# AdaLN-FFN block: the mixing weights' row scale moves from the weights to the mixed rows, and the start of the program is put in another order

## The diff under test

The diagonal matrices and the products with them are gone, and with them the load of the mixing weights in their first layout. The high and low parts are made straight from the transposed weights as loaded, times `y`. The row scales, spread over a row by four transposes (`norm_rows`), are copied to `dnrow`; VectorE multiplies each mixed bank by them into `ctf` in SBUF (`mixed`), ScalarE takes the high part from there, and the low parts of mixes 1 to 3 go from VectorE to GpSimd. The mixes alternate between banks 0, 1 and 4, 5, and a mix waits for the bank's multiply two mixes back. The first mix now runs ahead of and around the sums of squares, in two halves by columns; the square of the weights moves from ScalarE to GpSimd; the product with `a2` moves behind the first bank of the second mix.

```diff
@@ -109,6 +109,8 @@
               (2, 4, "act", "act"),
               (3, 0, "dve", "pool"), (3, 1, "act", "act"), (3, 2, "dve", "pool"), (3, 3, "dve", "pool"),
               (3, 4, "act", "act")]
+
+    LOW_MIXED_ON_POOL = (1, 2, 3)
...
                 ptl = sb("ptl", [P, 2, TPB, QP], F32R, inner)
         pth = [pth0, xh[:, 1].rearrange("p c n -> p (c n)").rearrange("p (k q) -> p k q", k=TPB)]
         maxima = downT.rearrange("p i d -> p (i d)").bitcast(F32)
+        dnrow = upT.rearrange("p c i -> p (c i)").bitcast(F32)[:, 0:B * D].rearrange("p (b o) -> p b o", b=B)
...
-        MIX_BANK = (6, 4)
+        SUM_BANK, ROW_BANK = 6, 7
+
+        def mix_bank(n, c):
+            return 4 * (n % 2) + c
+
         AMAX_BANK, HMAX_BANK, WARM_BANK = 1, 5, 7
         rrow = wvf[:, 0:B, :]
...
@@ -325,6 +333,12 @@
         hq_ready = {e: sem(f"hq_ready_{e}") for e in ("dve", "act", "pool")}
         yT_ps, yT_ready, stored = sem("yT_ps"), sem("yT_ready"), sem("stored")
+        def low_of_mixed(n, c):
+
+            on_pool = n in LOW_MIXED_ON_POOL
+            earlier = sum((m in LOW_MIXED_ON_POOL) == on_pool for m in range(n))
+            return ctl_pool if on_pool else ctl_dve, DC * earlier + c + 1
+
...
             sp.dma_start(wlT, two_tiles(mix_wT)).then_inc(ld_mixT, 16)
-            for c in range(DC):
-                sp.dma_start(xn[:, 0, c, half(0)], x_rows(0, c)[:, half(0)]).then_inc(ld_x0[0][c], 16)
-            sp.dma_start(wl[:], mix_w.rearrange("a (c p) n z -> p (a c) (n z)", p=P)).then_inc(ld_mix, 16)
+            for k in range(2):
+                s = slice(k * D, (k + 1) * D)
+                sp.dma_start(xn[:, 0, :, s], x[0].rearrange("(c p q) f -> p c (q f)", p=P, q=NQ)[:, :, s]).then_inc(
+                    ld_x0a[k], 16)
             sp.dma_start(wfT, two_tiles(l0_wT)).then_inc(ld_wf, 16)
             sp.dma_start(a1[:], two_tiles(l0_a1)).then_inc(ld_a1, 16)
             sp.dma_start(a2[:], two_tiles(l0_a2)).then_inc(ld_a2, 16)
             for c in range(DC):
-                sp.dma_start(xn[:, 0, c, half(1)], x_rows(0, c)[:, half(1)]).then_inc(ld_x0[1][c], 16)
+                sp.dma_start(xn[:, 0, c, half(1)], x_rows(0, c)[:, half(1)]).then_inc(ld_x0b[c], 16)
             for c in range(DC):
                 sp.dma_start(xn[:, 1, c, :], x_rows(1, c)).then_inc(ld_x1[c], 16)
...
-            def row_norms():
-                act.wait_ge(ld_mixT, 16)
-                act.activation(flat(wsq), flat(wlT), ACT.Square).then_inc(wsq_ready, 1)
-                act.wait_ge(s2_ready, 1)
-                act.activation(col("rt", 0, 4), col("s2", 0, 4), ACT.Sqrt).then_inc(rt_ready, 1)
-
-            def x0_hi(h, cs=range(DC)):
-                for c in cs:
-                    act.wait_ge(ld_x0[h][c], 16)
-                    copy(xh[:, 0, c, half(h)], xn[:, 0, c, half(h)], xh_ready)
+            def x0a_hi(k):
+                s = slice(k * D, (k + 1) * D)
+                act.wait_ge(ld_x0a[k], 16)
+                copy(xh[:, 0, :, s], xn[:, 0, :, s], xh_ready)
+
+            def x0b_hi(c):
+                act.wait_ge(ld_x0b[c], 16)
+                copy(xh[:, 0, c, half(1)], xn[:, 0, c, half(1)], xh_ready)
             def x1_hi(c):
                 act.wait_ge(ld_x1[c], 16)
@@ -444,15 +457,15 @@
             def mixT_hi(b):
                 act.wait_ge(ld_cols, 16)
+                act.wait_ge(ld_mixT, 16)
                 for i in range(DC):
-                    act.wait_ge(wT_ps, b * DC + i + 1)
-                    act.activation(wTh[:, b, i, :], ps[:, MIX_BANK[b] + i, 0:D], ACT.Copy,
+                    act.activation(wTh[:, b, i, :], wlT[:, i, :], ACT.Copy,
                                    scale=ycol[:, b * DC + i:b * DC + i + 1]).then_inc(wTh_ready, 1)
             def mixed_hi(n, cs=range(DC)):
                 for c in cs:
-                    act.wait_ge(ct_ps, n * DC + c + 1)
-                    copy(cth[:, n % 2, c, :], ps[:, c, :], cth_ready)
+                    act.wait_ge(ct_ready, n * DC + c + 1)
+                    copy(cth[:, n % 2, c, :], ctf[:, c, :], cth_ready)
             def layer0_out(n):
                 for c in range(DC):
@@ -463,16 +476,20 @@
                     act.wait_ge(x1T_ready, n * DC + c + 1)
                     copy(x1h[:, n // 2, c, half(n)], x1T[:, n, c, :], x1h_ready)
-            row_norms()
-            x0_hi(0)
             mixT_hi(0)
-            x0_hi(1, [0])
+            for k in range(2):
+                x0a_hi(k)
+            mixT_hi(1)
+            x0b_hi(0)
+            act.wait_ge(s2_ready, 1)
+            act.activation(col("rt", 0, 4), col("s2", 0, 4), ACT.Sqrt).then_inc(rt_ready, 1)
+            x0b_hi(1)
+            act.activation(col("junk"), ones[:, 0:1], ACT.Tanh)
             act.wait_ge(wa1T_ps, 1)
             copy(wa1T[:], blocks(2), wa1T_ready)
-            x0_hi(1, [1])
-            act.activation(col("junk"), ones[:, 0:1], ACT.Tanh)
+            act.wait_ge(dnrow_ps, 1)
+            copy(flat(dnrow), ps[:, ROW_BANK, :], dnrow_ready)
             mixed_hi(0)
-            mixT_hi(1)
             x1_hi(0)
             act.wait_ge(m_ps, 1)
             copy(mh[:], blocks(3), mh_ready)
...
+            def mixT_lo(b):
+                for i in range(DC):
+                    dve.wait_ge(wTh_ready, b * DC + i + 1)
+                    dve.scalar_tensor_tensor(out=wTl[:, b, i, :], in0=wlT[:, i, :],
+                                             scalar=ycol[:, b * DC + i:b * DC + i + 1], in1=wTh[:, b, i, :].bitcast(F32),
+                                             op0=ALU.mult, op1=ALU.subtract).then_inc(wTl_ready, 1)
+
+            mixT_lo(0)
+            for k in range(2):
+                s = slice(k * D, (k + 1) * D)
+                dve.wait_ge(xh_ready, k + 1)
+                low(xl[:, 0, :, s], xn[:, 0, :, s], xh[:, 0, :, s], xl_dve)
+            mixT_lo(1)
+
             dve.wait_ge(ss_ps, 1)
-            dve.tensor_scalar(col("s2", 0, 4), ps[:, 1, 0:4], MIX_SCALE * MIX_SCALE, 1e-8, ALU.mult,
+            dve.tensor_scalar(col("s2", 0, 4), ps[:, SUM_BANK, 0:4], MIX_SCALE * MIX_SCALE, 1e-8, ALU.mult,
                               ALU.add).then_inc(s2_ready, 1)
             dve.wait_ge(rt_ready, 1)
             link(dve.reciprocal(col("r0", 0, 4), col("rt", 0, 4)))
...
             dve.scalar_tensor_tensor(out=col("dn", 0, 4), in0=col("t0", 0, 4), scalar=1.5 * MIX_SCALE,
                                      in1=col("r0", 0, 4), op0=ALU.add, op1=ALU.mult).then_inc(dn_ready, 1)
-            dve.wait_ge(dn_ready, 1)
-
-            def row_scales(b):
-                for o in range(DC):
-                    dve.tensor_scalar(diag[:, b, o, :], ident[:], col("dn", o * B + b), None,
-                                      ALU.mult).then_inc(diag_ready, 1)
-
-            dve.wait_ge(ident_ready, 1)
-            row_scales(0)
-            for c in range(DC):
-                dve.wait_ge(xh_ready, c + 1)
-                low(xl[:, 0, c, half(0)], xn[:, 0, c, half(0)], xh[:, 0, c, half(0)], xl_dve)
-
-            def mixT_lo(b):
-                for i in range(DC):
-                    dve.wait_ge(wTh_ready, b * DC + i + 1)
-                    dve.scalar_tensor_tensor(out=wTl[:, b, i, :], in0=ps[:, MIX_BANK[b] + i, 0:D],
-                                             scalar=ycol[:, b * DC + i:b * DC + i + 1], in1=wTh[:, b, i, :].bitcast(F32),
-                                             op0=ALU.mult, op1=ALU.subtract).then_inc(wTl_ready, 1)
-
-            mixT_lo(0)
-            row_scales(1)
-
-            def mixed_lo(n, cs=range(DC)):
+
+            def mixed(n, cs=range(DC)):
                 for c in cs:
+                    if n >= 1:
+                        done, count = low_of_mixed(n - 1, c)
+                        dve.wait_ge(done, count)
+                        dve.wait_ge(cth_ready, (n - 1) * DC + c + 1)
+                    dve.wait_ge(ct_ps, n * DC + c + 1)
+                    dve.tensor_tensor(ctf[:, c, :].rearrange("p (k o) -> p k o", k=2),
+                                      ps[:, mix_bank(n, c), :].rearrange("p (k o) -> p k o", k=2),
+                                      dnrow[:, n // 2, :].unsqueeze(1).broadcast_to([P, 2, D]),
+                                      ALU.mult).then_inc(ct_ready, 1)
+
+            def mixed_lo(n):
+                for c in range(DC):
                     dve.wait_ge(cth_ready, n * DC + c + 1)
-                    low(ctl[:, n % 2, c, :], ps[:, c, :], cth[:, n % 2, c, :], ctl_ready)
-
+                    low(ctl[:, n % 2, c, :], ctf[:, c, :], cth[:, n % 2, c, :], ctl_dve)
+
+            dve.wait_ge(dnrow_ready, 1)
+            mixed(0)
             def layer0_add(n):
                 dve.wait_ge(ld_xT[n], 16)
                 for c in range(DC):
@@ -679,12 +702,11 @@
                                              op1=ALU.add, accum_out=col("xs", n * DC + c)).then_inc(x1T_ready, 1)
             mixed_lo(0)
-            mixT_lo(1)
             dve.wait_ge(mh_ready, 1)
```

(134 more changed lines are left out.)

## The program it belongs to

```python
# x (2,1024,256), cond (2,256); layer 0
w = scale * weight[:, :, :, 0] * y[:, None, :]            # (b, o, i)
dnorm = rsqrt(sum(w * w, axis=2, keepdims=True) + 1e-08)  # one number for each b and o: the row scale
w = w * dnorm
E = x.reshape(b, in_f, img_size)
m = einsum('boi,bil->bol', w, E).reshape(b, img_size, out_f)
h = m @ l0_w @ l0_aux1 @ l0_aux2                          # the kernel multiplies the three weights first
x = x + tanh(h + l0_bias)
# layer 1: X2 = x, X1 = cond broadcast
A = softmax(Q2 K2^T * s) - alpha * softmax(Q1 K1^T * s)
x = x + quantised_ffn(A @ (concat(X1, X2) @ Wv + bv))     # silu(gate) * up, down, with fake quantisation
```

## Where the time went without the edit

| what | value |
|---|---|
| median of 3 runs | 218.24 us |
| profiled execution, its own time | 218.03 us |
| its span | 216.2 us |
| PE busy | 206.8 us (96%) |
| DVE busy | 162.1 us (75%) |
| ACT busy | 115.7 us (53%) |
| POOL busy | 99.1 us (46%) |
| share of PE in the chain that ended last | 75% |

### Profiler output for the unedited kernel

How to read it: one execution, slowest core, us unless ns; L and a number is a source line. 1 busy time by engine, 2 the same in 40 slices (tenths; PEclk the granted TensorE clock), 3 DMA queues, 4 the chain that set the end, 5 groups by cost and what they waited for, 6 DMA issues and landing times.

```text
span 216.2 us, 3749 instructions
## 1 busy us (share of the span) xinstructions
PE 206.8 (96%) x1433; PEld 172.1 (80%) x1433; DVE 162.1 (75%) x335; ACT 115.7 (53%) x191; POOL 99.1 (46%) x111
## 2 busy tenths in 40 slices
PE   6999999999999999999999999999999899998894
PEld 3799888799999999999999999999999544433221
DVE  1555577987679478697785966958678788988995
ACT  3486645651247545182361732906418779875960
POOL 1046605422003517069196582783862044772780
PEclk9999999999999999999999999999999999999998
DMA  6999401910000000000000000000000000000027
GB/s 171 376 395 368 150 0 52 328 50 0 3 0 0 3 0 0 3 2 0 3 0 0 3 2 0 3 0 3 0 0 3 2 0 0 2 3 0 0 97 291
DMA packets 9121, 12.50 MB, mean 58 GB/s; under 512 B 784, under 2 KB 6160, under 8 KB 9104
## 3 DMA queue, kind: packets, MB, share of 16 engines
q1 hardware_dynamic: 8960, 12.26, 16.4%
q10 hardware_dynamic: 144, 0.01, 0.0%
HBM read 10.17 MB, written 2.10 MB: 57 GB/s over the span
## 4 chain that ended last, share of the span: by engine, by line
PE 75%; DVE 17%; ACT 3%; DMA 1%; issue 1%; DVEq 0%; ACTq 0%
PE ps L1107 53%; PE ps L1431 9%; DVE hi L980 3%; PE ps L1268 2%; PE ps L1091 2%; DVE x1T L970 2%; PE ps L1320 2%; DVE hmax L932 2%; DMA x1T<-in_mix_turned 1%; DVE downT L778 1%; PE ps L1148 1%; PE ps L1233 1%; PE ps L1142 1%; PE ps L1239 1%; PE ps L1172 1%
## 5 line engine op out<-in xcount | busy, mean ns | idle before, releaser
L512 ACT ACTIVATE prob<-prob 128x512 f32<-128x512 f32 x32 | 19.8, 620 | 35.5 <-DVE prob L801 35.5
L1107 PE MATMUL ps<-xh,x1h 128*128 128x256 f32 x128 | 37.2, 290 | 0.0
L1055 POOL TENSOR_TENSOR ptl<-prob,pth 128x512 fp32r<-128x512 f32 x16 | 20.3, 1293 | 36.6 <-ACT pth L428 36.6
L1107 PE MATMUL ps<-xh,x1l 128*128 128x256 f32 x128 | 36.2, 282 | 0.0
L1107 PE MATMUL ps<-xl,x1h 128*128 128x256 f32 x128 | 36.1, 282 | 0.0
L1107 PE MATMUL ps<-vh,ptl 128*128 128x258 f32 x112 | 31.6, 283 | 0.0
L778 DVE TENSOR_REDUCE downT<-ps 128x256 f32<-128x1024 f32 x16 | 19.5, 1217 | 12.2 <-PE ps L1107 12.2
L1055 POOL TENSOR_TENSOR ptl<-prob,xh 128x512 fp32r<-128x512 f32 x13 | 16.5, 1292 | 17.8 <-ACT xh L428 17.8
L1107 PEld LDWEIGHTS ps<-xh,x1h 128*128 128x128 f32 x128 | 24.4, 191 | 0.2
L1107 PEld LDWEIGHTS ps<-xl,x1h 128*128 128x128 f32 x128 | 24.4, 191 | 0.1
L1107 PEld LDWEIGHTS ps<-xh,x1l 128*128 128x128 f32 x128 | 24.4, 191 | 0.0
(11 more groups left out here) (222 smaller groups left out, 576.9 us busy)
## 6 DMA issues: line engine op xcount, KB each, us to landing
xTs<-in_x_turned SPq DMA_DIRECT2D x4, 512.0 KB, 8.6
result<-x1T SPq DMA_DIRECT2D x7, 256.0 KB, 2.1
xn<-in_x SPq DMA_DIRECT2D x4, 256.0 KB, 5.0
xn<-in_x SPq DMA_DIRECT2D x2, 512.0 KB, 6.7
wdn<-in_L_ffn_w_down SPq DMA_DIRECT2D x1, 704.0 KB, 7.4
wgn<-in_L_ffn_w_gate SPq DMA_DIRECT2D x1, 640.0 KB, 4.4
wun<-in_L_ffn_w_up SPq DMA_DIRECT2D x1, 640.0 KB, 5.3
a<-in_L_ffn_aux_weight SPq DMA_DIRECT2D x2, 256.0 KB, 5.3
```

The costliest lines, as they stand in the source:

```text
L512: act.activation(prob[:, 2 * k:2 * k + 2, :], prob[:, 2 * k:2 * k + 2, :], ACT.Exp, scale=ATT_SCALE).then_inc(p_ready, 1)
L1055: pool.tensor_tensor(ptl[:, g % 2, 2 * k:2 * k + 2, :], prob[:, 2 * k:2 * k + 2, :], pth[g % 2][:, 2 * k:2 * k + 2, :].bitcast(F32), ALU.s ...
L1107: last = pe.matmul(dst, a, b, start=(n == 0), stop=(n == len(passes) - 1))
```

## Forecast, written ahead of the run

TensorE, almost without gaps, was taken as the bound, its early lead lost at the third mix. 218.24 us before + 0.9 at the first query + 0.3 beside the bias sums = 219.4 us, range 217.0 to 221.0.

## Timing with the edit

The edit cost 2.8% of the run time.

The changed kernel takes 224.03 us (median of 4 runs, 223.7 to 224.84) against 218.21 us before: ratio 1.028, 95% interval 1.0253 to 1.0308. The forecast was 219.4 us, between 217.0 and 221.0; the sign was right, the size was not. The profiled execution is the longest of the four, 224.84 us with a span of 223.0, 6.8 more than the span before.

What follows compares the result with a forecast made beforehand.

Steps and rivals of the forecast that it cites:

- the sign: Whole kernel: slower, 219.4 us against 218.24; chance 0.44 for slower by over 0.5%, 0.31 for within 0.5%.
- The lead of 1.7 us at the first projection: TensorE up to the first projection: 4.61 us of products gone, about 2 us wait and 0.9 us transposes added.
- The lead ends at the third mix: Third mix: begins behind GpSimd's last low part of x, put at 20.5 to 22.9 us, no earlier than before.
- The way to a faster kernel that the forecast held open: Third mix keeps the 1.7 us lead as ScalarE rounds x early: 217.4 us; chance 0.25 for faster by over 0.5%.
- The last low part is what the first query waits for, 0.9 us late: First query: last mix's multiply, high part and GpSimd's two low parts end at 39.6 us against 38.7.
- The hold: Beside the bias sums: VectorE's SBUF-only operations wait out GpSimd's running low parts, up to 1 us, 0.3 counted.
- the attention behind follows and the shift stays: Attention behind the first query: follows TensorE, so the delay of 0.9 + 0.3 us carries to the end.

## Review

### Why the prediction was right on the sign and wrong on the size

**The lead of 1.7 us at the first projection: right in its total.** The forecast took 4.6 us of products out of TensorE's way and gave back a wait for operands and four transposes. The first projection starts at 18.43 us against 20.00, a lead of 1.6. Two things that this sum left out pull opposite ways, so part of the agreement is luck: the products for the sums of squares took 0.95 us instead of 1.87, and TensorE waited 0.5 us ahead of the transposes and 0.3 us ahead of the first projection. The transposes took 0.66 us, not 0.9.

**The lead ends at the third mix: right.** It was put down to GpSimd's last low part of x, which was forecast for 20.5 to 22.9 us, no earlier than before. It ran from 20.57 to 22.93 us (its end was 22.79 before); the third mix starts at 23.04 us (22.89 before), after 1.6 us without work. Nothing of the saving is left behind this point, in the kernel with the low parts back on VectorE as well, where the same wait is 1.6 us. The way to a faster kernel that the forecast held open, the third mix keeping its lead, did not come about.

**The last low part is what the first query waits for, 0.9 us late: wrong.** From the start of the last mix's multiply to the end of its low parts it took the 3.9 us of the forecast, 37.66 to 41.57 us. But the multiply began 2.0 us later than the low parts that stood in its place before (35.70), because the bias sums ahead of it (VectorE's products of a weight tile with a bias row, each summed) were held. And the product of the first query's scalar, a small TensorE product of sums over the bias vectors, which stands ahead of the query in TensorE's order, started at 42.43 us only, for VectorE's small sums that feed it were later still. The prediction followed the new GpSimd operations to their own reader, and counted almost nothing for the other VectorE operations beside them.

**The hold: the mechanism was right, the term was mis-sized.** The prediction saw that a VectorE operation on SBUF waits out a running GpSimd operation, gave it up to 1 us beside the bias sums and counted 0.3. The bias sums lost 1.8 us (0.82 and 0.97 us for the first two), and the two small additions ahead of the scalar lost another 2.06 us, 2.55 instead of 0.49, which the sum did not have at all. With what the third mix was late by, 0.15 us, they give the 4.0 us between 38.42 and 42.43. Not all of the last 2.06 us would come back if the two additions alone were freed: the last low parts end at 41.57 us and the query's first pass began at 42.88, so by these rows the estimate is 1.3 us at most. In the Trainium skill, the page "SBUF — State Buffer", section "Who interferes with whom", says that VectorE and GpSimd share one pair of SBUF ports, that whichever begins first has it for the whole instruction, and that a VectorE instruction with two SBUF inputs contends with a GpSimd instruction that reads SBUF while one with at most one such input, outside the two-port modes, does not. This case's traces agree: 1.23 and 1.39 us instead of 0.41 for a sum over two SBUF tiles, and no hold for the small sums once they read PSUM, 0.94 us for four. The two additions that were held, 2.55 us, read one tensor from SBUF beside a scalar for each partition, so here the number of tensors alone did not tell whether an operation is held.

**TensorE's clock: not in the sum.** The prediction said that the attention behind follows and the shift stays. But the wait of 4.4 us was followed by a granted clock of 0.50, the 1.2 GHz level of its two (2.4 the other), until about 48.5 us, and 36 passes that took 7.11 us took 9.71: 2.6 us. With 18 products in that wait and nothing else changed the same passes took 7.09 us, at a clock of 1.00 and 221.91 us in all. The Trainium skill, "TensorE: Matmul & The Clock Gate", section "What's actually happening", has the same two levels, 1.2 and 2.4 GHz, and says that activity releases the lower one; the trace agrees: passes of 512 columns followed each other every 0.43 us at the lower level against 0.23 before the change, TensorE stood still from 38.1 to 42.4 us before that, and the passes were fast again from about 48.6 us on, with no gap in between.

**The main cause** of the slower kernel as it stands is thus the move of low parts to GpSimd: in the profiled execution GpSimd's pairs hold the chain of VectorE that TensorE waits for by 3.9 us, and the clock's fall behind that wait adds 2.6. The kernel before with nothing but two such pairs added, their results unread, took 224.62 us, beside 224.03 for the whole change. The new place of the row scale is not free either. With the changed kernel's low parts back on VectorE it took 221.47 us, 2.6 less, and still 3.4 more than the kernel before beside it (218.07): VectorE then has the multiply besides the low parts, 1.4 us more ahead of the scalar, the bias sums begin 0.4 us later, and behind the wait of 1.9 us that is left the clock still fell in the profiled execution. The two costs do not simply add up, since either of them leaves TensorE with a wait at the same place.

### What to carry to other kernels

Before work is moved to an idle GpSimd, list which VectorE operations will run beside it. In this kernel nearly all that worked from SBUF alone waited for the end of a running GpSimd operation, whatever their own size. If they are a chain of small steps ahead of TensorE, the price is up to a whole GpSimd operation, 1.25 us here, for each step that meets one. A source left in PSUM took the small operations out of that. And a wait of a few microseconds on TensorE is to be priced with the slow passes that can follow it; filling a wait of 4.4 us with 18 spare products took 2.6 us off those passes here.

### What was not expected of the hardware

- Two columns cost as much as 512: each of the two additions of 128x2 elements ahead of the query's scalar waited out one GpSimd operation of 1.25 us, 2.55 us for both against 0.49 alone. Not every VectorE operation is held: the reciprocal of the scales, from SBUF to SBUF, took its 0.18 us at 10.13 us in the changed kernel with GpSimd at work since 10.08, while the product and the fused step behind it took 1.04 and 1.19 us instead of 0.16 each. What sets the reciprocal apart stays open.
- The hold works both ways: GpSimd's pair of low parts at 22.89 us took 3.47 us instead of 2.5, with two VectorE additions of 1.79 and 1.78 us beside it.
- The clock fell behind a wait of 1.9 us in one kernel and not behind one of 2.1 us in another (0.58 against 1.00 in the window from 42 to 46 us). In the first TensorE had worked at full speed for another 1.7 us behind the wait before it slowed down. What decides between them stays open; in both kernels single executions differ by 1.7 to 2.8 us, and their mean clocks with them. So do those of the kernel before: its slowest of seven, 220.14 us, had a mean clock of 0.984, and the others 0.999 or 1.000.
